# Weights stationary in blocks of 128x128 for the FFN's and experts' up-projections and the experts' Q and K

## The chip, the cores and the metric

One Trainium2 chip, eight cores. Each core runs the same program on its own two of the sixteen images; the cores exchange nothing. The metric is the device time of the slowest core in microseconds (us). The profile is one execution, told for its slowest core, core 0.

## The reference

A small vision tower in float32. Sixteen images of 96x96 are cut into 36 patches of 16x16, so each core has T = 72 tokens (two images), each of D = 256 features.

```
h  = tokenizer(patches)                        # W1, SiLU, W2
h  = norms and linear attention over qkv_w     # layer 0, 16 heads of 16
h  = h + w2(gelu(w1(norm(h)) + b1)) + b2       # layer-0 FFN, 256 -> 1024 -> 256
h  = h + MoE(norm(h))                          # 2 shared, 16 routed experts
h  = h + attention across the heads(norm(h))   # layer 1
x  = norm(h); gate = softmax(mean over tokens of x @ gate_w), the best 2 of 4
for e in 0..3:                                 # four encoder layers as experts
    q, k, v = split(x @ in_proj_w[e].T + in_proj_b[e])
    x1  = layernorm(x + softmax(q k / 4) v @ out_proj_w[e].T + ob)
    ff  = relu(x1 @ lin1_w[e].T + b1) @ lin2_w[e].T + b2    # 256 -> 1024 -> 256
    out += gate[e] * layernorm(x1 + ff)
out += h
```

## The kernel before

All weights stay in one SBUF tensor `w`, brought by one queue of SyncE in the order of use. Everything else is written out by hand, engine by engine; each engine works through its own list in order, and semaphores join the lists. TensorE's list (from L500) sets the order of the whole.

A matmul of TensorE has a stationary operand, which is loaded first, and a moving one, which streams through. In the kernel before, `project` (L506) makes the *tokens* stationary: for each of the C = 2 chunks of 128 features it loads 128x72 of `xt` and streams up to 512 columns of weights. The result has tokens on partitions. Where the next step needs features on partitions, ScalarE copies the product from PSUM to SBUF and `transpose_tokens` (L513) turns it on TensorE in blocks of 128 features, back into PSUM, where the reader adds the bias per feature.

**Layer-0 FFN** (L609 to L644; ScalarE L1028 to L1037). The bias of 1024 comes as two matmuls of a row of ones with `l0_b1` (L598, L609). Each of the two up-halves b (512 outputs, two matmuls) is copied to `ut` by ScalarE, transposed in four blocks, read with Gelu into `hid`, and `ffn_down` (L627) sums eight matmuls over it. The order interleaves: up 0, half of up 1, transposes 0, the rest of up 1, the residual, two down-matmuls, transposes 1, six down-matmuls.

**Experts' prelude** (L758 to L942). Expert 0's K and Q are projected apart (L909, L910), K copied by VectorE, Q by ScalarE, and transposed; the gate's logits, V of expert 0 and the scores follow. Expert 1's Q and K (`project_qk`, L761) come ahead of the first transposes of probabilities, expert 2's behind `project_out(0)`. On VectorE (from L1501) keys, scores' maximum, the mask of V (`values`, L1409), the gate's selection (`select`, L1242), and `norms` (L1460) stand one behind the other. A norm goes VectorE (sum, statistics), GpSimd (`root`, L435), VectorE (z), TensorE (`transpose_z1`), ScalarE (`affine1`, L1132: x1 in two chunks).

**Loop over the experts e** (L943 to L972), which runs expert e's FFN beside attention of expert n = e + 1: `up(e, 0)`, `up(e, 1)`, `transpose_probs(n)`, the eight transposes of the ups, `probs_values(n)`, and in `finish_attention` (L882) three down-matmuls, `transpose_out(n)`, Q and K of expert n + 2 or, at n = 2, V of n + 1; `project_out(n)`, V, `transpose_qk(n + 1)`, the other five down-matmuls, `transpose_z1(n)`, `scores(n + 1)`. So Q and K are projected two experts ahead. `probs_values(n)` waits for ScalarE's copy of the transposed probabilities (`probs_t`, L1116) and for `values(n)` on VectorE; that needs V copied by ScalarE (`copy_v`, L1144) and then spread by six transfers of SyncE's queue (L420 to L426). `up` waits for x1 chunk by chunk:

```python
for k in range(first, stop):
    pe.wait_ge(x1_ready, C * e + k + 1)
    product = nc.tensor.matmul(up_banks(e)[0][b][0:T, :], x1[:, k],
```

Relu with the bias reads the first half on VectorE (L1454), the second on ScalarE (L1156). `stay_warm` (L519) issues matmuls of zeros, 128x128 each, to keep TensorE occupied through the norms of the earlier layers.

## Time and profile before

| what | value |
|---|---|
| median of 3 runs, slowest core | 151.55 us (151.02 to 151.92) |
| span of the profiled execution, core 0 | 150.8 us |
| spans of the eight cores in it | 146.4 to 150.8 us |
| TensorE busy (PE), its weight loads (PEld) | 133.8 us, 80.2 us |
| VectorE (DVE), ScalarE (ACT), GpSimd (POOL) busy | 72.4, 48.3, 32.8 us |
| layer-0 FFN's first up-matmul | at 29.83 us |
| first up-matmul of experts 0, 1, 2, 3 | at 100.20, 114.52, 127.19, 138.65 us |

The profile gives no separate time for the profiled execution as a whole: its span runs from the first to the last instruction, and is 0.75 us under the median of the runs. A float32 matmul of the program stands as two records of the same shape in the trace, each with its own load; a transpose is one record. PE rows are matmuls, PEld rows the loads of their stationary operand. In a shape like `128*72 128x512`, 128*72 is the stationary operand and 128x512 the moving one. The end of a matmul record is modelled, so consecutive records overlap.

### The profile page before, as it was taken

Reading aid. Unit: us, or ns where it says so; the run is one execution under the profiler, and the core shown is the slowest. Engines: PE = TensorE matmul, PEld = TensorE weight load, DVE = VectorE, ACT = ScalarE, POOL = GpSimd, SP = SyncE. Lnnn points to the kernel's source line nnn. Section 1 sums busy time; section 2 is a strip of 40 time slices with the busy share of each in tenths; the row PEclk is TensorE's granted clock in tenths of the full one; section 3 lists DMA queues with packets and bytes.
Section 4 is the critical chain, followed back from the end, with each engine's and each line's share of the span. In section 5 each row is a group of like instructions: output and inputs, shape, how many; then the busy total and the mean of one; then the engine's idle time right before and its main releaser. Section 6 shows DMA issues by size and latency. Waiting matters only on the chain.

```text
span 150.8 us, 2130 instructions; the slowest of 8 cores (146.4 to 150.8 us)
## 1 busy us (share of the span) xinstructions
PE 133.8 (89%) x778; PEld 80.2 (53%) x778; DVE 72.4 (48%) x201; ACT 48.3 (32%) x126; POOL 32.8 (22%) x48
## 2 busy tenths in 40 slices
PE   5598897999899999896599897989999999999990
PEld 4254563536634665575378664434564565464350
DVE  0001653500574104498712667864467939945603
ACT  3001441352473341211220226245431832641320
POOL 8210200100100001246300490060014303501701
PEclk9999999999999999999956999999999999999998
DMA  4899999999999999999976000010001001000000
GB/s 114 157 289 337 323 348 328 341 342 341 337 289 294 347 335 356 341 299 349 339 168 147 26 0 0 14 49 0 0 0 52 11 2 49 10 0 4 0 0 20
DMA packets 7243, 25.47 MB, mean 169 GB/s; under 512 B 1317, under 2 KB 2425, under 8 KB 5881
## 3 DMA queue, kind: packets, MB, share of 16 engines
q1 hardware_dynamic: 6800, 25.11, 52.6%
q10 hardware_dynamic: 434, 0.24, 0.8%
q8 instruction: 6, 0.10, 0.2%
q14 instruction: 3, 0.02, 0.1%
HBM read 24.61 MB, written 0.07 MB: 164 GB/s over the span
## 4 chain that ended last, share of the span: by engine, by line
PE 59%; DVE 16%; issue 8%; DMA 6%; POOL 4%; SPq 3%; ACT 2%; POOLq 0%; DVEq 0%; ACTq 0%
PE f_bank L509 7%; PE a_bank L509 6%; PE a_bank L674 5%; PE f_bank L860 5%; DMA w<-in_weights 4%; PE f_bank L877 3%; PE a_bank L548 2%; SPq L426 2%; POOL rstd L438 2%; PE f_bank L526 2%; PE a_bank L630 2%; DMA w<-w 2%; PE a_bank L526 2%; PE s_bank L522 2%; PE s_bank L844 2%
## 5 line engine op out<-in xcount | busy, mean ns | idle before, releaser
L438 POOL TENSOR_TENSOR rstd<-var_eps,minus_half 72x1 f32<-72x1 f32 x14 | 8.1, 583 | 99.5 <-DVE var_eps L1220 93.9
L877 PE MATMUL f_bank<-w,hid 128*72 128x256 f32 x64 | 15.5, 382 | 0.0
L1218 DVE BATCH_NORM_STATS2 stats<-a_bank 72x6 f32<-72x256 f32 x4 | 1.7, 428 | 24.2 <-PE a_bank L674 8.4
L509 PE MATMUL a_bank<-w,xt 128*72 128x256 f32 (+1 forms) x40 | 12.8, 445 | 0.5 <-ACT xt L1026 0.5
L860 PE MATMUL f_bank<-w,x 128*72 128x512 f32 x24 | 11.0, 597 | 0.2 <-ACT x L1135 0.2
L509 PE MATMUL f_bank<-w,xt 128*72 128x512 f32 (+1 forms) x28 | 10.2, 505 | 0.9 <-DVE xt L1237 0.6
L877 PEld LDWEIGHTS f_bank<-w,hid 128*72 128x72 f32 x64 | 8.6, 143 | 3.8
L674 PE MATMUL a_bank<-w,scratch 128*72 128x256 f32 x36 | 8.3, 380 | 0.1
L509 PEld LDWEIGHTS a_bank<-w,xt 128*72 128x72 f32 x40 | 5.8, 153 | 4.4 <-issue 2.8
L548 PE MATMUL a_bank<-w,scratch 128*72 128x256 f32 x12 | 5.6, 640 | 2.6 <-DMA w<-in_weights 2.6
L993 ACT ACTIVATE z<-centred,rstd 72x128 f32<-72x128 f32 x5 | 2.0, 401 | 18.3 <-POOL rstd L438 18.3
L509 PEld LDWEIGHTS f_bank<-w,xt 128*72 128x72 f32 x28 | 3.8, 143 | 5.3 <-issue 4.2
L522 PE MATMUL s_bank<-zeros 128*128 128x128 f32 x36 | 6.5, 329 | 0.0
L860 PEld LDWEIGHTS f_bank<-w,x 128*72 128x72 f32 x24 | 3.1, 142 | 5.9 <-issue 5.0
L1135 ACT ACTIVATE x<-f_bank,bias 128x72 f32<-128x72 f32 x8 | 2.8, 407 | 10.4 <-PE f_bank L516 10.4
L674 PEld LDWEIGHTS a_bank<-w,scratch 128*72 128x72 f32 x36 | 4.9, 143 | 2.4 <-issue 0.2
L522 PEld LDWEIGHTS s_bank<-zeros 128*128 128x128 f32 x36 | 5.5, 227 | 0.3
L522 PEld LDWEIGHTS f_bank<-zeros 128*128 128x128 f32 x38 | 5.0, 195 | 1.0 <-issue 0.7
L526 PE MATMUL a_bank<-row,first_row 128*72 128x256 f32 (+2 forms) x16 | 5.4, 453 | 0.0
L1258 DVE COPY z<-a_bank 72x256 f32<-72x256 f32 x1 | 0.4, 421 | 10.4 <-PE a_bank L548 10.4
L548 PEld LDWEIGHTS a_bank<-w,scratch 128*72 128x72 f32 x12 | 2.6, 234 | 5.2 <-DMA scratch<-in_patches 3.7
L1114 ACT ACTIVATE scratch<-scratch 100x576 f32<-100x576 f32 x4 | 2.7, 681 | 7.0 <-DVE scratch L1438 7.0
(264 smaller groups left out, 260.3 us busy)
## 6 DMA issues: line engine op xcount, KB each, us to landing
w<-in_weights SPq DMA_DIRECT2D x10, 1024.0 KB, 25.2
w<-in_weights SPq DMA_DIRECT2D x6, 768.0 KB, 20.6
w<-in_weights SPq DMA_DIRECT2D x8, 512.0 KB, 16.8
w<-in_weights SPq DMA_DIRECT2D x12, 256.0 KB, 17.0
w<-in_residuals SPq DMA_DIRECT2D x1, 1440.0 KB
w<-w SPq DMA_DIRECT2D x18, 36.0 KB
kc<-in_constants SPq DMA_DIRECT2D x1, 279.0 KB, 7.6
scratch<-in_patches ACTq DMA_DIRECT2D x3, 72.0 KB, 6.1
```

Source lines behind the costliest of these rows:

```text
L426: sp.dma_start(v_copies[TOK * s:TOK * (s + 1), i], v_tok[toks_of[i]]).then_inc(ev_dma, 16)
L438: nc.gpsimd.tensor_tensor(rstd[:, n:n + 1], var_eps[:, n:n + 1], minus_half[:], ALU.pow).then_inc(rstd_ready, 1)
L509: last = nc.tensor.matmul(o, lhs[:, k], weight(name, k, n, cols), start=start and k == 0, stop=stop and k == kn - 1)
L522: nc.tensor.matmul(o[:, 0:P], zeros[:], zeros[:], start=True, stop=True)
L526: return nc.tensor.matmul(o, first_row[:, 0:o.shape[0]], row[:, rowat[name]][:, cols], start=True, stop=False)
L548: last = nc.tensor.matmul(a_bank[0][0:T, 0:D], xp[:, k], w[:, D * k:D * (k + 1)], start=k == 0, stop=k == KP - 1)
L630: last = nc.tensor.matmul(total, hid[:, k], weight("l0_down", k, D, slice(0, D)), start=False, stop=k == FB - 1)
L674: last = nc.tensor.matmul(total, act_t[:, e0 + j], weight(f"moe_down{g}", j, D, slice(0, D)), start=False, stop=e0 + j == MOE - 1)
L844: product = nc.tensor.matmul(o, ot[:, k], weight(f"e{e}_out", k, D, slice(0, D)), start=k == 0 and not last, stop=k == C - 1)
L860: product = nc.tensor.matmul(up_banks(e)[0][b][0:T, :], x1[:, k], weight(f"e{e}_up", k, FF, slice(BANK * b, BANK * (b + 1))), start=k == 0 ...
L877: product = nc.tensor.matmul(o, hid[:, k], weight(f"e{e}_down", k, D, slice(0, D)), start=k == 0 and not last, stop=k == FB - 1)
L1135: a.activation(x1[:, c], features(f_bank[2], c), ACT.Identity, scale=bc(f"e{e}_g1", c), bias=bc(f"e{e}_be1", c)).then_inc(x1_ready, 1)
```

## The change

The weights of the FFN's and the experts' up-projections, and of the experts' Q and K, become the stationary operand, in blocks of 128 input by 128 output features, and the 72 tokens move (`project_transposed`). The product has features on partitions, so the copies to `ut` and `qk` and the transposes behind them go. The bias of the layer-0 FFN is added per feature by ScalarE's Gelu, so its two bias matmuls go, and its 1024 values move from `rows` to `biases`. Each up-half is 8 matmuls in place of 2. `up` waits for both chunks of x1, the wait for the previous expert's FFN sum moves from the second up-half to the first down-matmul, and Q and K are projected one expert ahead rather than two, Q behind `transpose_out`, K behind `project_out`.

The diff, cut to its core (what is left out are names of semaphores and tensors, and where the host puts the bias):

```diff
+TILE = P
...
-    names = [("tok_b1", C), ("g1", C), ("be1", C), ("g2", C), ("be2", C)]
+    names = [("tok_b1", C), ("g1", C), ("be1", C), ("g2", C), ("be2", C), ("l0_b1", FB)]
...
-ROWS = {"tok_b2": D, "l0_qkv_b": 3 * D, "l0_out_b": D, "l0_b1": FF, "l0_b2": D, "l1_qkv_b": 3 * D, "l1_out_b": D,
+ROWS = {"tok_b2": D, "l0_qkv_b": 3 * D, "l0_out_b": D, "l0_b2": D, "l1_qkv_b": 3 * D, "l1_out_b": D,
...
-        def qk_banks(e):
-
-            return (f_bank[1], f_bank[0], f_bank[2]) if e == 1 else (a_bank[0], a_bank[1], a_bank[3])
-
-        def up_banks(e):
-
-            if e + 1 < EXPERTS:
-                return f_bank[0:2], (f_bank[2], f_bank[0])
-            return (a_bank[0], a_bank[2]), (f_bank[2], a_bank[1])
+        def q_bank(e):
+            return f_bank[0] if e == 1 else a_bank[1]
+
+        def k_bank(e):
+            return f_bank[2] if e == 1 else a_bank[3]
+
+        eup_bank = [f_bank[0], f_bank[2]]
...
+            def project_transposed(o, rhs, name, n, first, blocks):
+
+                for j in range(blocks):
+                    for k in range(C):
+                        for s in range(0, P, TILE):
+                            at = first + P * j + s
+                            last = nc.tensor.matmul(o[s:s + TILE, T * j:T * (j + 1)], weight(name, k, n, slice(at, at + TILE)),
+                                                    rhs[:, k], start=k == 0, stop=k == C - 1)
                 return last
...
-            add_bias(up_bank[0][0:T, :], "l0_b1", slice(0, BANK))
...
-            add_bias(up_bank[1][0:T, :], "l0_b1", slice(BANK, FF))
             stay_warm(f_bank[2], "norm1")
             norm_transposed()
...
-            def ffn_up(b, k):
-                last = nc.tensor.matmul(up_bank[b][0:T, :], xt[:, k], weight("l0_up", k, FF, slice(BANK * b, BANK * (b + 1))),
-                                        start=False, stop=k == C - 1)
-                if k == C - 1:
-                    last.then_inc(up_full, 1)
-
-            def ffn_transpose(b):
-                pe.wait_ge(up_copied, b + 1)
-                transpose_tokens([f_bank[2], f_bank[0]][b], ut[:, BANK * b:], FB // 2).then_inc(up_t_full, 1)
-
-            def ffn_down(first, stop):
-                for k in range(first, stop):
-                    pe.wait_ge(hid_ready, k // (FB // 2) + 1)
-                    last = nc.tensor.matmul(total, hid[:, k], weight("l0_down", k, D, slice(0, D)),
-                                            start=False, stop=k == FB - 1)
-                return last
-
-
-            for k in range(C):
-                ffn_up(0, k)
-            ffn_up(1, 0)
-            ffn_transpose(0)
-            ffn_up(1, 1)
+            for b in range(2):
+                project_transposed(up_bank[b], xt, "l0_up", FF, BANK * b, FB // 2).then_inc(up_full, 1)
             add_residual(total, h[:])
             wait_weight("l0_down")
-            ffn_down(0, 2)
-            ffn_transpose(1)
-            ffn_down(2, FB).then_inc(sum_full, 1)
+            for k in range(FB):
+                pe.wait_ge(hid_ready, k + 1)
+                last = nc.tensor.matmul(total, hid[:, k], weight("l0_down", k, D, slice(0, D)),
+                                        start=False, stop=k == FB - 1)
+            last.then_inc(sum_full, 1)
...
-            def project_qk(e):
+            def project_k(e):
                 wait_weight(f"e{e}_qkv")
-                project(qk_banks(e)[0][0:T, :], xt, f"e{e}_qkv", 3 * D, slice(0, 2 * D)).then_inc(eqk_full, 1)
+                project_transposed(k_bank(e), xt, f"e{e}_qkv", 3 * D, D, C).then_inc(k_full, 1)
+
+            def project_q(e):
+                wait_weight(f"e{e}_qkv")
+                project_transposed(q_bank(e), xt, f"e{e}_qkv", 3 * D, 0, C).then_inc(q_full, 1)
...
-            def transpose_qk(e):
-                pe.wait_ge(eqk_copied, e + 1)
-                _, q_t, k_t = qk_banks(e)
-                transpose_tokens(k_t, qk[:, D:]).then_inc(eqk_t_full, 1)
-                transpose_tokens(q_t, qk).then_inc(eqk_t_full, 1)
...
-            def up(e, b, first=0, stop=C):
+            def up(e, b):
                 wait_weight(f"e{e}_up")
-                if b and 0 < e < EXPERTS - 1:
-
-                    pe.wait_ge(ffn_taken, e)
-                for k in range(first, stop):
-                    pe.wait_ge(x1_ready, C * e + k + 1)
-                    product = nc.tensor.matmul(up_banks(e)[0][b][0:T, :], x1[:, k],
-                                               weight(f"e{e}_up", k, FF, slice(BANK * b, BANK * (b + 1))),
-                                               start=k == 0, stop=k == C - 1)
-                if stop == C:
-                    product.then_inc(eup_full, 1)
-
-            def transpose_up(e, b):
-                pe.wait_ge(eup_copied, 2 * e + b + 1)
-                transpose_tokens(up_banks(e)[1][b], ut[:, BANK * b:], FB // 2).then_inc(eup_t_full, 1)
+                pe.wait_ge(x1_ready, C * (e + 1))
+                project_transposed(eup_bank[b], x1, f"e{e}_up", FF, BANK * b, FB // 2).then_inc(eup_full, 1)
             def down(e, first, stop):
                 wait_weight(f"e{e}_down")
                 o, last = f_bank[1][0:T, 0:D], e == EXPERTS - 1
+                if e and first == 0 and not last:
+
+                    pe.wait_ge(ffn_taken, e)
                 for k in range(first, stop):
...
                     down(e, 0, 3)
                     transpose_out(n)
-                    if n + 2 < EXPERTS:
-                        project_qk(n + 2)
-                    else:
-                        project_v(n + 1)
+                    project_q(n + 1)
+                    project_v(n + 1)
                     project_out(n)
-                    if n + 2 < EXPERTS:
-                        project_v(n + 1)
-                    transpose_qk(n + 1)
+                    project_k(n + 1)
                     down(e, 3, FB)
                     transpose_z1(n)
                     scores(n + 1)
...
-            wait_weight("e0_qkv")
-            project(f_bank[2][0:T, 0:D], xt, "e0_qkv", 3 * D, slice(D, 2 * D)).then_inc(first_k_full, 1)
-            project(qk_banks(0)[0][0:T, 0:D], xt, "e0_qkv", 3 * D, slice(0, D)).then_inc(eqk_full, 1)
-            pe.wait_ge(first_k_copied, 1)
-            transpose_tokens(qk_banks(0)[2], qk[:, D:]).then_inc(eqk_t_full, 1)
+            project_k(0)
+            project_q(0)
             add_bias(f_bank[0][0:T, 0:EXPERTS], "gate_b")
             pe.wait_ge(means_ready, 1)
             for c in range(C):
                 last = nc.tensor.matmul(f_bank[0][0:T, 0:EXPERTS], xm_t[:, c].rearrange("p i t -> p (i t)"), gt[:, c],
                                         start=False, stop=c == C - 1)
             last.then_inc(logits_full, 1)
-            pe.wait_ge(eqk_copied, 1)
-            transpose_tokens(qk_banks(0)[1], qk).then_inc(eqk_t_full, 1)
             project_first_v(0)
             scores(0)
             project_first_v(1)
-            project_qk(1)
+            project_k(1)
             transpose_probs(0)
             probs_values(0)
             pe.wait_ge(gate_in, 1)
-            transpose_qk(1)
+            project_q(1)
             transpose_out(0)
             project_v(1)
             project_out(0)
-            project_qk(2)
             scores(1)
...
                 up(e, 0)
                 if e == 0:
-                    pe.wait_ge(eqk_copied, 3)
                     pe.wait_ge(gate_ready, 1)
                     nc.tensor.transpose(a_bank[0][0:EXPERTS, 0:T], gw[:], ident(tokens, T)).then_inc(gate_t_full, 1)
                 if n < EXPERTS:
...
                         pe.wait_ge(gate_t_ready, 1)
                         nc.tensor.matmul(base, gw_t[:], be2_rows[:], start=False, stop=True).then_inc(base_full, 1)
                     transpose_probs(n)
-                    transpose_up(e, 0)
-                    transpose_up(e, 1)
                     probs_values(n)
                     finish_attention(n, e)
                 else:
-                    up(e, 1, 0, 1)
-                    transpose_up(e, 0)
-                    up(e, 1, 1, C)
+                    up(e, 1)
                     pe.wait_ge(x1_b_ready, e + 1)
+                    pe.wait_ge(ffn_taken, e)
                     nc.tensor.matmul(f_bank[1][0:T, 0:D], ident(tokens, T), x1_b, start=True, stop=False)
-                    down(e, 0, 1)
-                    transpose_up(e, 1)
-                    down(e, 1, FB)
+                    down(e, 0, FB)
...
-                a.activation(ut[:, BANK * b:BANK * (b + 1)], [f_bank[1], a_bank[0]][b][0:T, :], ACT.Copy
-                             ).then_inc(up_copied, 1)
-                act_e.wait_ge(up_t_full, b + 1)
-                f = slice(FB // 2 * b, FB // 2 * (b + 1))
-                a.activation(hid[:, f].rearrange("p f t -> p (f t)"), [f_bank[2], f_bank[0]][b][:, 0:FB // 2 * T], ACT.Gelu
-                             ).then_inc(hid_ready, 1)
+                for j in range(FB // 2):
+                    k = FB // 2 * b + j
+                    a.activation(hid[:, k], features([f_bank[1], a_bank[0]][b], j), ACT.Gelu, bias=bc("l0_b1", k)
+                                 ).then_inc(hid_ready, 1)
...
-                act_e.wait_ge(eqk_t_full, 2 * e + 2)
+                act_e.wait_ge(q_full, e + 1)
                 if e == 0:
                     act_e.wait_ge(pads_zero, 2)
                 for c in range(C):
-                    a.activation(qt[:, c, 0:T], features(qk_banks(e)[1], c), ACT.Identity, bias=bc(f"e{e}_bq", c)
+                    a.activation(qt[:, c, 0:T], features(q_bank(e), c), ACT.Identity, bias=bc(f"e{e}_bq", c)
...
-            def copy_qk(e):
-                act_e.wait_ge(eqk_full, e + 1)
-
-                act_e.wait_ge(eqk_t_full, 2 * e)
-                a.activation(qk[:], qk_banks(e)[0][0:T, :], ACT.Copy).then_inc(eqk_copied, 1)
...
-            def up_copy(e, b):
-                act_e.wait_ge(eup_full, 2 * e + b + 1)
-                a.activation(ut[:, BANK * b:BANK * (b + 1)], up_banks(e)[0][b][0:T, :], ACT.Copy
-                             ).then_inc(eup_copied, 1)
-
             def relus(e):
-                act_e.wait_ge(eup_t_full, 2 * e + 2)
+                act_e.wait_ge(eup_full, 2 * e + 2)
...
                     queries(n + 1)
-                if n + 2 < EXPERTS:
-                    copy_qk(n + 2)
                 affine1(n)
...
-            act_e.wait_ge(eqk_full, 1)
-            a.activation(qk[:, 0:D], qk_banks(0)[0][0:T, 0:D], ACT.Copy).then_inc(eqk_copied, 1)
             queries(0)
             exponentials(0)
             probs_t(0)
-            copy_qk(1)
...
-            copy_qk(2)
             for e in range(EXPERTS):
                 n = e + 1
                 if n < EXPERTS:
                     exponentials(n)
-                up_copy(e, 0)
                 if e == 0:
                     act_e.wait_ge(gate_t_full, 1)
                     a.activation(gw_t[:], a_bank[0][0:EXPERTS, 0:T], ACT.Copy).then_inc(gate_t_ready, 1)
-                up_copy(e, 1)
...
-                dve.wait_ge(eqk_t_full, 2 * e + 1)
+                dve.wait_ge(k_full, e + 1)
                 for c in range(C):
-                    kt = qk_banks(e)[2][:, T * c:T * (c + 1)]
+                    kt = k_bank(e)[:, T * c:T * (c + 1)]
...
-                dve.wait_ge(eup_t_full, 2 * e + 1)
+                dve.wait_ge(eup_full, 2 * e + 1)
                 for j in range(FB // 2):
-                    v.tensor_scalar(hid[:, j], up_banks(e)[1][0][:, T * j:T * (j + 1)], bc(f"e{e}_b1", j),
+                    v.tensor_scalar(hid[:, j], eup_bank[0][:, T * j:T * (j + 1)], bc(f"e{e}_b1", j),
...
-            dve.wait_ge(first_k_full, 1)
-            v.tensor_copy(qk[:, D:], f_bank[2][0:T, 0:D]).then_inc(first_k_copied, 1)
```

## Rows read from the trace of the kernel before

**Rows 1.** The page: busy time of the engines, and TensorE's granted clock in 40 slices.
```profile
PE 133.8 (89%) x778; PEld 80.2 (53%) x778; DVE 72.4 (48%) x201; ACT 48.3 (32%) x126; POOL 32.8 (22%) x48
...
PEclk9999999999999999999956999999999999999998
```
**Rows 2.** Instructions in order of time, TensorE: start us, us, engine, line, operation.
```profile
81.75 1.95 PE L522 MATMUL f_bank<-zeros 128*128 128x128 f32 x16
...
86.56 0.40 PE L916 MATMUL f_bank<-gt,xm_t 128*72 128x4 f32 x4
...
107.78 1.88 PE L509 MATMUL a_bank<-w,xt 128*72 128x512 f32 x4
...
111.22 0.29 PE L516 MATMUL s_bank<-kc,qk 72*128 72x72 f32 x2
111.35 0.29 PE L516 MATMUL a_bank<-kc,qk 72*128 72x72 f32 x2
111.47 2.32 PE L877 MATMUL f_bank<-w,hid 128*72 128x256 f32 x10
```
**Rows 3.** Groups by line and shape: busy us, mean ns of one record | idle before.
```profile
L877 PE MATMUL f_bank<-w,hid 128*72 128x256 f32 x64 | 15.5, 382 | 0.0
...
L509 PE MATMUL f_bank<-w,xt 128*72 128x512 f32 x16 | 7.2, 594 | 0.0
...
L522 PE MATMUL f_bank<-zeros 128*128 128x128 f32 x38 | 4.9, 275 | 0.0
...
L916 PE MATMUL f_bank<-gt,xm_t 128*72 128x4 f32 x4 | 0.4, 206 | 0.0
...
L522 PEld LDWEIGHTS f_bank<-zeros 128*128 128x128 f32 x38 | 5.0, 195 | 1.0 <-issue 0.7
...
L509 PEld LDWEIGHTS f_bank<-w,xt 128*72 128x72 f32 x28 | 3.8, 143 | 5.3 <-issue 4.2 <-DVE xt L1240 0.5
...
L516 PEld LDWEIGHTS f_bank<-kc,ut 72*128 72x128 f32 x36 | 3.0, 142 | 1.7 <-ACT ut L1153 0.7 <-ACT ut L1032 0.7
```
**Rows 4.** TensorE in order of time, layer-0 FFN, first up-projection.
```profile
29.83 1.91 PE L618 MATMUL f_bank<-w,xt 128*72 128x512 f32 x4
```
**Rows 5.** The chain that ended last, in order of time, prelude of the experts.
```profile
84.55 1.08 PE f_bank L509 x4
...
88.27 0.65 PE s_bank L800 x16
```
**Rows 6.** VectorE in order of time, prelude: keys, then the norm's last step.
```profile
94.40 0.94 DVE L1429 SCALAR_TENSOR_TENSOR scratch<-f_bank,bias,kc 128x288 f32<-128x288 f32 x2
...
98.80 0.41 DVE L1224 TENSOR_SCALAR z<-w,mv,rstd 72x256 f32<-72x256 f32 x1 [0.73 <-POOL rstd L438]
```
**Rows 7.** TensorE in order of time, prelude: expert 2's Q and K.
```profile
96.38 1.88 PE L509 MATMUL a_bank<-w,xt 128*72 128x512 f32 x4
```
**Rows 8.** TensorE in order of time, expert 1; [idle before <- what ended it].
```profile
114.52 3.64 PE L860 MATMUL f_bank<-w,x 128*72 128x512 f32 x8
118.00 0.68 PE L810 MATMUL a_bank<-kc,scratch 100*108 100x100 f32 x6
...
119.69 0.67 PE L825 MATMUL a_bank<-scratch 108*36 108x48 f32 x24 [0.37 <-DVE scratch L1420]
...
123.80 2.32 PE L877 MATMUL f_bank<-w,hid 128*72 128x256 f32 x10
126.25 0.35 PE L516 MATMUL f_bank<-kc,z 72*128 72x72 f32 x2
```
**Rows 9.** ScalarE in order of time, expert 1: both chunks of x1, four Relus.
```profile
113.97 0.71 ACT L1135 ACTIVATE x<-f_bank,bias 128x72 f32<-128x72 f32 x2 [1.27 <-PE f_bank L516]
...
119.36 0.95 ACT L1159 ACTIVATE hid<-f_bank,bias 128x72 f32<-128x72 f32 x4
```
**Rows 10.** TensorE in order of time, prelude: probabilities' transposes, then products with V.
```profile
91.52 0.68 PE L810 MATMUL a_bank<-kc,scratch 100*108 100x100 f32 x6
92.71 0.67 PE L825 MATMUL a_bank<-scratch 108*36 108x48 f32 x24 [0.51 <-ACT scratch L1118]
```

More of the change, by code:

```diff
@@ L297, in build_tower @@
         sum_full = sem("sum_full")
[L298 removed]
+        up_full, hid_ready = sem("up_full"), sem("hid_ready")
         var_ready, rstd_ready = sem("var_ready"), sem("rstd_ready")
@@ L330, in build_tower @@
             sem(n) for n in ("gate_t_full", "gate_t_ready", "base_full", "base_ready"))
-        first_k_full, first_k_copied = sem("first_k_full"), sem("first_k_copied")
-        eqk_full, eqk_copied, ev_full, ev_ready = (sem(n) for n in ("eqk_full", "eqk_copied", "ev_full", "ev_ready"))
+        ev_full, ev_ready = sem("ev_full"), sem("ev_ready")
         ev_copied, ev_dma = sem("ev_copied"), sem("ev_dma")
-        eqk_t_full, q_ready, k_ready = sem("eqk_t_full"), sem("q_ready"), sem("k_ready")
+        k_full, q_full, q_ready, k_ready = sem("k_full"), sem("q_full"), sem("q_ready"), sem("k_ready")
         scores_full, scores_in, exp_ready, p_t_full, p_t_ready = (
@@ L339, in build_tower @@
             sem(n) for n in ("attn_full", "z1_ready", "z1_t_full", "x1_ready", "x1_b_ready"))
-        eup_full, eup_copied, eup_t_full, relu_act, relu_dve = (
-            sem(n) for n in ("eup_full", "eup_copied", "eup_t_full", "relu_act", "relu_dve"))
+        eup_full, relu_act, relu_dve = (sem(n) for n in ("eup_full", "relu_act", "relu_dve"))
         gain2_gated, ffn_full, ffn_taken, ffn_centred, acc_ready, out_dma = (
@@ L511, in project @@
                 return last
+            def project_transposed(o, rhs, name, n, first, blocks):
[5 more added lines that the diff above has]
+                                                    rhs[:, k], start=k == 0, stop=k == C - 1)
+                return last
             def transpose_tokens(o, src, n=C):
@@ L1149, in copy_v @@
                 a.activation(v_tok, a_bank[2][0:T, 0:D], ACT.Copy).then_inc(ev_copied, 1)
-            def up_copy(e, b):
-                act_e.wait_ge(eup_full, 2 * e + b + 1)
-                a.activation(ut[:, BANK * b:BANK * (b + 1)], up_banks(e)[0][b][0:T, :], ACT.Copy
-                             ).then_inc(eup_copied, 1)
             def relus(e):
-                act_e.wait_ge(eup_t_full, 2 * e + 2)
+                act_e.wait_ge(eup_full, 2 * e + 2)
                 for j in range(FB // 2):
-                    a.activation(hid[:, FB // 2 + j], features(up_banks(e)[1][1], j), ACT.Relu, bias=bc(f"e{e}_b1", FB // 2 + j)
+                    a.activation(hid[:, FB // 2 + j], features(eup_bank[1], j), ACT.Relu, bias=bc(f"e{e}_b1", FB // 2 + j)
                                  ).then_inc(relu_act, 1)
@@ L1567 @@
     vectors = {"tok_b1": a["L0_tok_b1"], "g1": a["L0_attn_g1"], "be1": a["L0_attn_be1"],
-               "g2": a["L0_attn_g2"], "be2": a["L0_attn_be2"]}
+               "g2": a["L0_attn_g2"], "be2": a["L0_attn_be2"], "l0_b1": a["L0_attn_b1"]}
     for e in range(EXPERTS):
```

4 lines of the change are left out of this document (1 added, 3 removed).

## The prediction, made before the changed kernel was run

> **What bounds the kernel now.** I read the page first, then TensorE's rows in order of time, then, wherever TensorE paused, the chain of waits and the rows of VectorE and ScalarE. The page says that TensorE is busy 89% of the span, and that it was granted the full one of its two clock levels (2.4 GHz) but for two slices in the middle, in the attention over heads, with about half [rows 1]. So the question is what each new matmul costs on TensorE, and where TensorE was waiting anyway. A matmul here is two records, a transpose one. The pitch of records, (busy time less one record's duration) over (count less one), is 429 ns for 512 moving columns, (1.88 - 0.594) / 3, and 215 ns for 256, (2.32 - 0.382) / 9; four transposes with 72 moving columns pass in 111.47 - 111.22 = 0.25 us, 63 ns each [rows 2, 3]. These are bound by the stream: 256 more columns cost 214 ns, 0.83 each, and the load of the next weights hides.
>
> The layer-0 FFN and the experts are TensorE-bound: in expert 1, all the way from its up-projection at 114.52 to the next norm's transposes at 126.25, the rows mark one wait, 0.37 us [rows 8]. The prelude ahead of expert 0 is not: VectorE runs keys, the gate's selection, the attention sum and the norm one after another from 94.40 to 99.21 [rows 6], and the chain of waits goes through it. TensorE projects expert 2's Q and K at 96.38 in that shadow [rows 7].
>
> **The price of the new form.** An up-half (512 outputs) was 2 matmuls, 4 records of 429 ns, 1.72 us. It becomes 4 blocks x 2 chunks x 2 = 16 records, each with 72 moving columns and a load of 128 columns. No such record is in the trace. From below, the pitch is 63 ns (the transposes, whose stream is as long); from above it is load and stream one after the other, 112 + 63 = 175. The nearest rows are the 16 warming records with 128 loaded and 128 moving columns: (1.95 - 0.275) / 15 = 112 ns [rows 2, 3]. Is that load or stream? Streams take about 2 ns on top of 0.83 a column, which would give 109. The gate's records, 72 loaded and only 4 moving, can't be bound by the stream and come every (0.40 - 0.206) / 3 = 65 ns: 72 x 0.83 = 60 and 5 more. The warming records fit the same, 128 x 0.83 + 5 = 112, and the recorded durations of the loads, 143 ns for 72 columns and 195 for 128 [rows 3], differ by about as much. So I take **112 ns**, bound by the load: 1.79 us for an up-half, 0.07 more than before, and 1.79 for an expert's Q and K (16 records) against 1.72.
>
> The Trainium skill (TensorE: Matmul & The Clock Gate, "LDWEIGHTS (loading the stationary operand)") speaks against this change: a load takes its column count over 1.2 GHz whatever moves, so 128 columns cost 107 ns for a stream of 72. With that as the pitch the sum below would come out about 1.0 us lower; no row here has such a pitch.
>
> What goes from TensorE: 4 transposes per up-half (0.25 us) and 4 per expert's Q and K (0.25).
>
> **The sum, stage by stage, on the profiled core** (minus is earlier).
>
> Layer-0 FFN, from 29.83 [rows 4]. TensorE runs through. 32 x 112 = 3.58 take the place of 8 x 429 = 3.43, and 8 transposes, 0.50, go: **-0.35**. The eight Gelus on ScalarE follow their half: four such reads take 0.95 [rows 9] and some 0.3 from the matmul's end, within the other half's 1.79; the second four have the residual's 0.43 and four down-matmuls, 1.72, ahead of them. The bias matmuls that go ran while VectorE divided and normalised: nothing won. The shorter memset and the longer bias transfer lie beside the first weight loads.
>
> Prelude. From the first matmul at 84.55 to the scores at 88.27 [rows 5] came K and Q, copies, transposes, gate and the first V. Now: K 0.9, Q 0.9, gate 0.4 (6 x 65), V 0.86 (4 x 215), 0.2 of fill and change of mode, so scores about 0.4 sooner; expert 1's Q and K no longer hold the next transposes either, so **-0.45**, and VectorE's chain moves by that. Expert 2's Q and K (1.72) leave this place, but they lay in VectorE's shadow: **0**. Then a new wait: the first up-matmul used to start on the first chunk of x1, now on both. ScalarE's two chunks take 0.71 together [rows 9], the second ends 0.31 after the first: **+0.31**. Expert 0 starts at -0.14.
>
> Expert 0. Ups, 32 records and a fill: +0.17. Here the ups' transposes are *not* won: they stood between the transposes of the probabilities and the products with V, which wait for ScalarE's copy in any case. Where nothing stood between, in the prelude, that took 92.71 - 91.52 = 1.19 us [rows 10]. Q, V, output, K (0.9 + 0.86 + 0.86 + 0.9) replace Q and K, output, V, transposes (1.72 + 0.86 + 0.86 + 0.25): -0.17. Both chunks for the next: +0.31. Expert 1 starts at **+0.17**.
>
> Expert 1. Ups +0.17. The products with V started 118.00 to 119.69, 1.69 us, after the probabilities' transposes, being late for the copies of V that go through the DMA queue [rows 8]. V now comes after Q alone, 1.76 us behind the attention output's transposes where it was 3.44 for expert 2: some 1.7 earlier, so only the 1.2 for ScalarE is left: -0.45. Then the dear part: every expert's Q and K moved back, and expert 3's are now projected *here*, not during expert 0, whose place expert 2's took. The total is the same, but the 1.72 that were free in the prelude are now in a TensorE-bound place: 1.79 less 0.25 of transposes, **+1.53**. That work hides VectorE's norm, for which TensorE stood about 0.29 (126.25 - 123.80 - 10 x 0.215) [rows 8]. Both chunks: +0.27. Expert 2 starts at **+1.40**.
>
> Expert 2: ups +0.17, ScalarE without its two copies ahead -0.10, both chunks +0.31: +1.78. Expert 3 has no probabilities to hide behind, so its 8 transposes are won: +0.15 - 0.50 - 0.04 of waits on copies, **+1.39** at the last matmul. Norm and store behind it stay. The wait for the previous expert's FFN sum moves from the second up-half to the down-projection, later by the products with V; VectorE has that sum microseconds before, and what queues behind it, the down-matmuls, needs VectorE's Relu anyhow. The first Relus on VectorE stay behind the V products' mask in its queue, as before.
>
> With the FFN's -0.35: **+1.0 us**. The profiled span is 150.8; the median of the runs, 151.55, is 0.75 above it, which I carry over: **152.5 us**. 0.5%, 0.76 us, is about what a measurement of this kernel can tell from no change; the forecast is slower by a little more. On the path stand about 208 of the new records (FFN 32, first Q and K 16, ups 128, experts 2 and 3 32), so a nanosecond of pitch is 0.21 us.
>
> **Rivals.**
> (a) *No change: the bare load.* The 5 ns on top may come from streams that fill the slot; with short ones the loads could run end to end at 0.83 x 128 = 107: 208 x 5 = 1.0 less, **151.5**. Against it: the gate's streams were shorter still and paid the 5. 0.24. (The Trainium skill's sentence above, read as a pitch, gives the same.)
> (b) *Faster: loads as cheap as the transposes'*, which also load 128 columns and come every 63 ns [rows 2]. Each record would save 49 ns: FFN 1.5, prelude 0.75, expert 0 2.2, expert 3 1.5; in experts 1 and 2 VectorE's sums and V's mask, which now end just ahead, would bind, and about 1.1 is won: 7 us, **145.5**. At a pitch below 107 the change is no loss, below 103 it is faster. Against it: the transposes' loads are recorded at 142 ns, the plain ones of 128 columns at 195 [rows 3]. With pitches half-way, 0.13.
> (c) *Much slower: the clock.* With 72 columns in a pitch of 112 ns TensorE streams half the time, and might be granted the lower level, as after its long wait in the middle. Two slices of 3.77 us at 0.5 and 0.6 [rows 1] cost 3.4 us: **156**. Against it: probabilities' transposes and products with V are as thin and had the full clock. 0.05.
> (d) *Load and stream in series*, 175 ns: 208 x 63 = 13 more, **165**. The warming and the gate's records both overlap. 0.03.
>
> The rest, 0.55, is the forecast, with a range of its own of 151.7 to 153.6. For eight in ten the range takes in (a) and the upper edge of (b); above, one more wait that I haven't seen, such as Relu or mask late in two experts by 0.4. It leaves out most of (b), (c) and (d): 150.2 to 154.3. Faster by over 0.5%: (b), 0.13. Within: (a) and the forecast's lower part, 0.24 + 0.10. Slower: 0.53.
>
> **What the profile after would show.** The new records every 112 ns, loads back to back, 1.8 us per half; in experts 0 to 2 TensorE idle some 0.5 us for the probabilities' copy, where the ups' transposes stood; 0.2 to 0.3 us of wait for the second chunk ahead of each expert; over 1 us of idle TensorE beside VectorE's selection; expert 1 longer by 1.2 us, expert 3 and the FFN shorter by nearly 0.4 each. A pitch under 105 ns, or an expert 1 that isn't longer, would prove me wrong.

## The result, and the profile after

The changed kernel takes **160.59 us** (median of 4 runs, 159.75 to 162.91); the kernel before, run beside it, 151.74 (4 runs, 151.02 to 152.46): ratio 1.057 [1.050, 1.065]. Forecast were 152.5 and at most 154.3. (Ratios here and below leave out executions in which one die ran over 1% longer than the other at a lower clock, or which took over 1.5% more than the fastest of the same kernel, so that they can differ from the quotient of the medians.) The profiled execution is the one of 162.91 us, with a span of 160.6; its mean granted clock over the eight cores, 0.925, is like that of the other three, 0.913 to 0.926.

The page, which answers to [rows 1]: engines' busy time, and TensorE's granted clock in 40 slices.

```profile
PE 139.5 (87%) x882; PEld 102.3 (64%) x882; DVE 72.0 (45%) x200; ACT 41.9 (26%) x118; POOL 32.0 (20%) x48
...
PEclk9999975556999999999969999555589999999999
```

Before, the clock fell once, in slices 21 and 22, in the attention over heads. Now it falls twice more, in slices 6 to 10 (ahead of and in the layer-0 FFN) and 26 to 30 (expert 0), and TensorE is "busy" there almost twice as long with the same work, at 1.2 GHz. The page is that of the slowest core, 6; the cores differ widely (149.9 to 160.6 us). Two of them, by the view of stretches: around the FFN's bias matmuls of old, in the prelude, in expert 0. Behind the busy times stand the granted clock, the DMA share and GB/s.

```profile
core 6: us, PE busy (x) PEld busy (x) DVE busy (x) ACT busy (x) POOL busy (x), PEclk, DMA share, GB/s
20.00:28.00 8.00, 6.12 (x26) 4.25 (x27) 3.03 (x11) 1.54 (x6) 0.55 (x1) 0.61 1.00 345
88.00:96.00 8.00, 6.96 (x83) 5.67 (x82) 5.13 (x13) 2.27 (x8) 4.58 (x5) 1.00 0.00 0
96.00:118.00 22.00, 19.60 (x113) 15.08 (x112) 8.67 (x28) 5.18 (x18) 2.60 (x4) 0.61 0.04 12
...
core 7: us, PE busy (x) PEld busy (x) DVE busy (x) ACT busy (x) POOL busy (x), PEclk, DMA share, GB/s
20.00:28.00 8.00, 5.38 (x39) 4.08 (x40) 2.97 (x10) 2.45 (x5) 0.55 (x1) 1.00 1.01 336
88.00:96.00 8.00, 6.42 (x63) 4.64 (x61) 5.13 (x18) 2.16 (x8) 2.62 (x2) 0.79 0.02 7
96.00:118.00 22.00, 19.49 (x192) 16.14 (x193) 14.17 (x37) 7.62 (x25) 5.69 (x9) 1.00 0.06 19
```

Core 7 kept the full level in expert 0 and so shows what the plan costs. TensorE in order of time, answering to [rows 7, 8, 10]:

```profile
96.78 0.34 PE L524 MATMUL f_bank<-kc,z 72*128 72x72 f32 x2 [1.27 <-DVE z L1163]
...
98.02 1.98 PE L517 MATMUL f_bank<-x,w 128*128 128x72 f32 x16 [0.46 <-ACT x L1093]
...
99.90 1.95 PE L517 MATMUL f_bank<-x,w 128*128 128x72 f32 x16
...
103.59 0.67 PE L810 MATMUL a_bank<-scratch 108*36 108x48 f32 x24 [0.51 <-ACT scratch L1076]
104.20 1.52 PE L853 MATMUL f_bank<-w,hid 128*72 128x256 f32 x6
...
112.52 3.76 PE L517 MATMUL f_bank<-x,w 128*128 128x72 f32 x32 [0.25 <-ACT x L1093]
...
117.31 0.67 PE L810 MATMUL a_bank<-scratch 108*36 108x48 f32 x24 [0.51 <-DVE scratch L1359]
...
126.32 3.76 PE L517 MATMUL f_bank<-x,w 128*128 128x72 f32 x32 [0.24 <-ACT x L1093]
...
138.07 3.76 PE L517 MATMUL f_bank<-x,w 128*128 128x72 f32 x32 [0.47 <-ACT x L1093]
```

The pitch of the new record is (3.76 - 0.276) / 31 = 112 ns, as forecast. The reader sees every wait that was forecast: 0.51 for the copy of the probabilities in place of the ups' transposes, 0.24 to 0.47 for the second chunk of x1 (0.2 to 0.3 had been forecast), over a microsecond (1.27) beside VectorE's selection and norm. Expert 0 takes 112.52 - 98.02 = 14.5 us. On core 6 the same instructions:

```profile
101.90 3.66 PE L517 MATMUL f_bank<-x,w 128*128 128x72 f32 x16
...
105.47 3.62 PE L517 MATMUL f_bank<-x,w 128*128 128x72 f32 x16
...
112.70 2.83 PE L853 MATMUL f_bank<-w,hid 128*72 128x256 f32 x6
...
123.28 1.98 PE L517 MATMUL f_bank<-x,w 128*128 128x72 f32 x16 [0.25 <-ACT x L1093]
```

Sixteen records take 3.62 for 1.95 and six down-matmuls 2.83 for 1.52, little better than half speed; the last row, the first half of expert 1's ups, is back at the full level. Expert 0 takes 21.4 us here, 20.5 to 20.7 on cores 2, 3 and 4, 14.4 to 14.5 on the other four.

### The profile page after: what moved, and what is told of

It is laid out like the page before. It is cut to its first block, busy times and chain, and to the rows that moved or that the text cites. A ratio compares the mean times of both kernels' runs of the same rounds, so it can differ in the third digit from the quotient of the medians.

```text
span 160.6 us, 2323 instructions; the slowest of 8 cores (149.9 to 160.6 us)
## 1 busy us (share of the span) xinstructions
PE 139.5 (87%) x882; PEld 102.3 (64%) x882; DVE 72.0 (45%) x200; ACT 41.9 (26%) x118; POOL 32.0 (20%) x48
## 4 chain that ended last, share of the span: by engine, by line
PE 61%; DVE 18%; issue 8%; POOL 4%; DMA 4%; ACT 3%; POOLq 0%; ACTq 0%; DVEq 0%
PE f_bank L517 9%; PE f_bank L853 6%; PE f_bank L507 5%; PE a_bank L661 5%; PE a_bank L507 5%; PE a_bank L517 4%; DMA scratch<-in_patches 4%; PE a_bank L629 3%; POOL rstd L436 3%; PE a_bank L810 2%; PE s_bank L517 2%; PE s_bank L829 2%; DVE stats L1157 2%; PE s_bank L530 2%; PE a_bank L556 2%
## 5 line engine op out<-in xcount | busy, mean ns | idle before, releaser
L517 PEld LDWEIGHTS f_bank<-x,w 128*128 128x128 f32 x128 | 18.0, 227 | 2.7 <-issue 2.7
L517 PE MATMUL f_bank<-x,w 128*128 128x72 f32 x128 | 18.5, 312 | 1.0 <-ACT x L1093 1.0
L507 PE MATMUL a_bank<-w,xt 128*72 128x256 f32 x28 | 8.7, 441 | 0.5 <-ACT xt L986 0.5
L507 PE MATMUL f_bank<-w,xt 128*72 128x512 f32 (+1 forms) x20 | 7.3, 510 | 0.6 <-DVE xt L1176 0.6
L517 PE MATMUL a_bank<-xt,w 128*128 128x72 f32 x40 | 7.6, 361 | 0.0
L517 PEld LDWEIGHTS a_bank<-xt,w 128*128 128x128 f32 x40 | 7.3, 277 | 0.0
L1389 DVE TENSOR_TENSOR on<-a_bank,mx 36x256 f32<-36x256 f32 x8 | 3.4, 422 | 7.3 <-PE a_bank L810 7.0
L517 PEld LDWEIGHTS f_bank<-xt,w 128*128 128x128 f32 x32 | 5.6, 261 | 0.5 <-issue 0.4
L530 PE MATMUL f_bank<-zeros 128*128 128x128 f32 x38 | 5.7, 306 | 0.0
L517 PE MATMUL f_bank<-xt,w 128*128 128x72 f32 x32 | 5.6, 345 | 0.0
## 6 DMA issues: line engine op xcount, KB each, us to landing
w<-in_weights SPq DMA_DIRECT2D x12, 256.0 KB, 16.9
```

The costliest lines, as they stand in the source:

```text
L507: last = nc.tensor.matmul(o, lhs[:, k], weight(name, k, n, cols), start=start and k == 0, stop=stop and k == kn - 1)
L517: last = nc.tensor.matmul(o[s:s + TILE, T * j:T * (j + 1)], weight(name, k, n, slice(at, at + TILE)), rhs[:, k], start=k == 0, stop=k == C ...
L530: nc.tensor.matmul(o[:, 0:P], zeros[:], zeros[:], start=True, stop=True)
L1389: v.tensor_tensor(on[r].rearrange("p (n d) -> p n d", d=HD), a_bank[2][r, 0:D].rearrange("p (n d) -> p n d", d=HD), mx[r].unsqueeze(2).to_ ...
```

## The experiments

Two theories. **Theory 1 (cover):** the bias matmuls and expert 2's Q and K, wide streams, stood where TensorE otherwise waits; without them it waits and transposes, and the clock falls. **Theory 2 (thin records):** a new record streams 72 columns, 60 of its 112 ns, and so loses the clock by itself. For each run the table gives the time, the kernel before beside it, the ratio (none where too few executions are left for one), and the granted clock of cores 0 to 7 in the profiled execution, in the three stretches above.

| kernel | us / before | ratio | 20 to 28 us | 88 to 96 us | 96 to 118 us |
|---|---|---|---|---|---|
| before | 151.55 | | all 1.00 | all 1.00 | all 1.00 |
| changed | 160.59 / 151.74 | 1.057 [1.050, 1.065] | .79 x6, .61, 1.00 | .79 .79 .97 .83 .79 .79 1.00 .79 | 1.00 1.00 .62 .67 .69 1.00 .61 1.00 |
| cover_ffn | 159.43 / 152.89 | 1.044 [1.038, 1.050] | all 1.00 | 1.00 .79 .86 1.00 .59 .97 .88 1.00 | .61 .69 .66 .69 .69 .62 .65 1.00 |
| cover_qk | 155.56 / 152.89 | | 1.00 .79 1.00 .79 x5 | all 1.00 | .92, 1.00 x7 |
| cover_both | 155.61 / 152.89 | 1.018 [1.010, 1.027] | all 1.00 | all 1.00 | .92 1.00 .92 .92 .77 1.00 .92 1.00 |
| qk_alone | 154.63 / 152.89 | 1.013 [1.005, 1.020] | all 1.00 | 1.00 .79 .79 .84 .79 .58 .87 1.00 | .92 1.00 1.00 .90 .92 1.00 .97 .92 |
| ups_alone | 158.66 / 154.0 | 1.033 [1.010, 1.057] | all 1.00 | all 1.00 | 1.00 x4, .77 1.00 .92 .77 |
| ffn_alone | 154.43 / 154.0 | 1.011 [1.003, 1.018] | .79 .79 1.00 x4, .79 1.00 | all 1.00 | 1.00 .92 1.00 x6 |
| wide0 | 154.5 / 154.0 | 1.014 [1.000, 1.029] | all 1.00 | .82, 1.00 x7 | .99 1.00 .92 1.00 x5 |
| thick | 154.84 / 152.87 | 1.014 [1.008, 1.019] | all .79 | 1.00 .94 1.00 x6 | 1.00 .87 1.00 .92 .85 .92 1.00 .92 |
| thick_both | 153.26 / 152.87 | | all 1.00 | all 1.00 | all 1.00 |
| best | 152.37 / 154.0 | 1.001 [0.995, 1.007] | all 1.00 | all 1.00 | all 1.00 |
| best2 | 152.53 / 152.87 | 0.990 [0.985, 0.995] | all 1.00 | .79 1.00 .79 1.00 x3, .79 1.00 | all 1.00 |
| best3 | 152.57 / 153.04 | 0.987 [0.979, 0.995] | all 1.00 | .84, 1.00 x4, .79 1.00 1.00 | .98, 1.00 x7 |

Each row of clocks is one execution. Over all executions and cores the mean granted clock is 0.921 for the changed kernel, 0.934 for cover_ffn, 0.967 for cover_both, 0.956 for thick, 0.976 for thick_both and 0.974 for the kernel before beside these last two, so the profiled executions tell no other story. The kernel before may lose more than its profile shows: a core's mean goes down to 0.943 in some of its executions, for 0.964 at least in the profiled one, and no profile says where.

**Stand-ins for the lost streams, in the changed kernel.** Their results are read by nobody.

```
+ matmul(up_bank[0][0:T], first_row[:, 0:T], row[:, 0:BANK])      # cover_ffn, cover_both: where the bias
+ matmul(up_bank[1][0:T], first_row[:, 0:T], row[:, BANK:FF])     # matmuls stood, behind y_full and l0_out
+ matmul(f_bank[1][0:T, 0:D], xt[:, 0], e1_qkv columns 0:D)       # cover_qk, cover_both: behind project_k(1)
+ project(a_bank[0][0:T], xt, "e2_qkv", columns 0:2 * D)          #   behind project_out(0)
```

> The changed kernel, with the two bias matmuls of the layer-0 FFN (128x72 stationary, 512 moving) issued again in their old places, their results unused. Theory 1 (cover): the clock falls near 22 us because wide streams that ran in TensorE's waits are gone; with them back no core falls to the lower level between 20 and 40 us, and the FFN from norm to norm takes 10.5 us on every core (10.9 before, 10.5 to 16 in the changed kernel); the falls at 90 to 117 us stay, and the time comes to about 158. Theory 2 (thin records): the clock falls because the new records stream half the time; then the fall near 22 us stays or moves into the up-projection, and the time stays near 160.6.

> The changed kernel, with wide matmuls in the experts' prelude whose results are unused: one of 256 moving columns behind expert 1's K, and expert 2's Q and K (two matmuls of 512) behind the first output projection, where they stood before. Theory 1 (cover): no core falls to the lower level between 85 and 120 us, expert 0 takes 14.5 us on every core (14.3 before; 14.5 to 21.4 in the changed kernel), time about 154 to 155, as the fall near 22 us stays. Theory 2 (thin records): expert 0 with its thin up-projections still falls on several cores and takes 20 us or more there; time 158 or more.

> Both sets of unused wide matmuls together in the changed kernel. Theory 1 (cover): granted clock as in the kernel before (0.96 to 0.99), time 152.5 plus or minus 1, what the prediction worked out without the clock. Theory 2 (thin records): clock under 0.94 on most cores, time over 156.

Each stand-in takes away the fall behind its own place. The bias matmuls' place on core 0, in the changed kernel and with the stand-in:

```profile
19.91 0.68 PE L602 MATMUL f_bank<-scratch,xt 128*64 128x136 f32 x8 [0.38 <-DVE scratch L1227]
21.62 0.39 PE L608 MATMUL a_bank<-kc,scratch 100*128 100x100 f32 x2 [1.03 <-DVE scratch L1235]
22.54 1.95 PE L507 MATMUL a_bank<-w,xt 128*72 128x256 f32 x4 [0.53 <-ACT xt L986]
```

```profile
21.05 0.68 PE L602 MATMUL f_bank<-scratch,xt 128*64 128x136 f32 x8 [0.38 <-DVE scratch L1229]
21.66 1.08 PE L606 MATMUL f_bank<-row,first_row 128*72 128x512 f32 x2
22.76 0.39 PE L609 MATMUL a_bank<-kc,scratch 100*128 100x100 f32 x2
23.68 1.05 PE L507 MATMUL a_bank<-w,xt 128*72 128x256 f32 x4 [0.53 <-ACT xt L988]
```

In the first, TensorE waits 1.03 us, and the output projection then takes 1.95 for 1.05: the clock has fallen already, ahead of any new record. With cover_qk one core still falls in expert 0, with both stand-ins five, and the time, 155.61, lies between what the two theories gave: theory 1 isn't all.

**One part of the change alone, on the kernel before.** qk_alone has K and Q in the new form and order, wide ups; ups_alone the experts' ups; ffn_alone the layer-0 FFN, bias matmuls gone.

```
- project_qk, copy_qk, transpose_qk;  qk_alone: + project_k(e), project_q(e), one expert ahead
- up(e, b) wide, up_copy, transpose_up;  ups_alone: + project_transposed(eup_bank[b], x1, ...)
- add_bias x2, ffn_up, ffn_transpose;  ffn_alone: + project_transposed(up_bank[b], xt, "l0_up", ...)
```

> The kernel before, with only the experts' Q and K in the new form and order; FFN and up-projections wide as before, with their copies and transposes. Theory 1 (cover): the wide Q and K matmuls are gone from the prelude's waits, so the clock falls there, between 85 and 100 us, on several cores, and expert 0 takes longer although its up-projections are wide; nothing falls near 22 us; time 154 to 157. Theory 2 (thin records): few thin records are left, so the clock stays as before and the time is the one without the clock, about 152.5 (Q and K 0.45 sooner in the prelude, 1.5 more in expert 1).

> The kernel before, with only the experts' up-projections in the new form; queries and keys, and with them all that TensorE did in its waits, stay as they were, and so does the layer-0 FFN. The sum of the prediction for these parts alone, without a change of clock: 32 records of 112 ns and a fill for 8 of 429 ns, +0.17 in each of four experts; both chunks of x1 instead of one, about +0.3 four times; the ups' transposes won in expert 3 alone, -0.5: +1.3 us. Theory 1 (the clock fell because wide streams in TensorE's waits are gone): expert 0 keeps the full clock on all cores, and the time is +1.0 to +1.5 us. Theory 2 (the thin records lower the clock themselves): falls in expert 0, behind 97 us, on several cores, and more than +2 us.

> The kernel before, with only the layer-0 FFN's up-projection in the new form, and the two bias matmuls gone with nothing in their place. Without a change of clock -0.35 us. Theory 1: a fall of the clock near 22 us on most cores, that begins ahead of the new records; from norm to norm 12 to 16 us on those cores in place of 10.9, and the time +0.5 to +2 us. Theory 2: a fall, if any, begins behind the first new records, near 27 us. Nothing falls in the experts by either.

Moving Q and K costs the clock in the prelude or behind it on every core, with the ups wide: theory 1, though the few new records in the prelude are thin as well. The ups alone, with the wide streams in place, lose it in expert 0 on three cores: theory 2, though the ups' own transposes are gone too and leave the wait for the probabilities' copy bare. On two of the three the fall begins 1.5 to 1.8 us into the ups, ahead of that wait. The sum in that expectation, +1.3, was too high: where the clock held, expert 0's first up to the last matmul came to 46.4 us for 46.0 to 46.2, and expert 1 took 12.6 as before; why it hid its longer ups was not pursued. In ffn_alone the clock fell at 22 to 24 us on three cores only, and near 29 us, among the new records, on two more (from norm to norm 13.8 us there, 10.5 where it held). Core 1 fell once more at 99.5, in expert 0, which is as before in this kernel; neither theory had that. So either theory accounts for a part of the cores.

**Expert 0's ups wide again,** with copies and transposes, in cover_both:

```
  def up(e, b):
+     if e == 0: wide matmuls and copies as before
```

> The changed kernel with both stand-ins for the lost streams (the FFN's and those for expert 2's queries and keys), and with expert 0's up-projection wide as before, with its copies and transposes. By the sum of the prediction about +0.8 us over the kernel before, if the clock holds everywhere. Theory 2 (expert 0's thin up-projection starts the falls that were left behind 98 us): these falls are gone on all cores, ratio 1.003 to 1.008. Theory 1 alone (still too little stream ahead of expert 0): they stay on some cores, ratio 1.012 to 1.02.

Behind 98 us no core falls; core 2 falls at 97.7, ahead of its ups, and core 0 at 93.2. Expert 0 takes 14.4 us on seven cores. The ratio's interval is too wide for either number.

**The same records, more columns.** The direct test of theory 2: nothing is taken away or put in a wait, each new record only moves 56 columns more.

```
- matmul(o[:, T * j:T * (j + 1)], weight block, rhs[:, k])
+ matmul(o[:, P * j:P * (j + 1)], weight block, rhs flat [:, T * k:T * k + P])   # xt, x1: a third chunk of zeros behind
```

> The changed kernel, in which each new record moves 128 columns in place of 72: the 72 of the tokens and 56 behind them, whose results nobody reads. By the warming records (128 loaded, 128 moving, 112 ns) the pitch should stay at 112 to 113 ns, so that TensorE's plan keeps its length, and the gaps and lost stand-ins are those of the changed kernel. Theory 2 (the new records lower the clock because TensorE streams only half of each pitch): the long falls in expert 0 go or become short, expert 0 takes 14.5 to 16 us on every core in place of 20 to 21 on half of them, and the time is 4 to 6 us below the changed kernel's, 153 to 157. Theory 1 (only the wide streams lost from the waits count): falls and time as in the changed kernel, 158 to 162. By both, the fall near 22 us, ahead of the first new record, stays on most cores.

> The same 128 moving columns, and both stand-ins (the FFN's two 512-wide matmuls, and those for expert 2's queries and keys). If waits and thin records together are all that lowered the clock, no core has a fall outside the attention over heads, and the time is what the sum of the prediction gave without the clock, about +1.0 us: ratio 1.004 to 1.010. If something else of the change costs time, it is above 1.012.

TensorE in order of time, core 0 of thick, where the clock held:

```profile
96.67 2.02 PE L522 MATMUL f_bank<-x,w 128*128 128x128 f32 x16 [0.46 <-ACT x L1103]
...
98.59 1.99 PE L522 MATMUL f_bank<-x,w 128*128 128x128 f32 x16
```

56 columns more lengthen a half by 0.04 us, and the kernel becomes 5.75 us *faster* than the changed one. Expert 0 takes 14.7 to 17.3 us where it took up to 21.4 (17.3 on two cores is above what was expected); its falls, on five cores, begin at 95.1 to 97.6, around the waits ahead of the ups, and are over by 102.8, where the changed kernel's ended at 111.7 to 117.4. The one near 22 us is there on all eight cores. With the stand-ins as well, no core loses the clock outside the attention over heads and the last 1.3 us:

```profile
core 0: us, PE busy (x) PEld busy (x) DVE busy (x) ACT busy (x) POOL busy (x), PEclk, DMA share, GB/s
20.00:28.00 8.00, 6.89 (x42) 4.12 (x41) 3.45 (x12) 2.56 (x6) 0.55 (x1) 1.00 1.00 331
88.00:96.00 8.00, 6.26 (x60) 3.73 (x55) 6.79 (x20) 1.65 (x6) 1.75 (x3) 1.00 0.06 16
96.00:118.00 22.00, 20.26 (x195) 16.59 (x194) 14.20 (x38) 7.84 (x25) 5.25 (x8) 1.00 0.06 16
```

The time says less than the clock: 153.26 for 152.87 beside it, in a spread of 152.00 to 155.59, neither bears out nor refutes the ratio expected. So both theories hold. Lost cover starts falls: the one near 22 us goes with the FFN's stand-ins and stays with wider records. Thin streams start them too (between 88 and 96 us seven cores fell in the changed kernel and one in thick; in expert 0 five in cover_both and none in thick_both) and keep the clock down once it has fallen. With both mended, the loss of clock is gone.

**The new form in part.** It stays only where it shortens TensorE's work on the path, with cover kept. best: FFN with its two stand-ins, first K and Q, expert 3's ups; best2: without expert 3; best3: best2 with 128 moving columns.

> The kernel before, with the new form only where the runs so far show that it saves work of TensorE on the path: the layer-0 FFN (two 512-wide matmuls into an unused place kept where the bias matmuls stood), the first expert's keys and queries, and expert 3's up-projection. All other up-projections, queries and keys as before, in their old places. By the measured stages: FFN -0.4, start of the experts -0.4, expert 3 -0.4: -1.2 us, 0.8% faster. Theory 1: no new fall of the clock. Theory 2: a fall behind the new records in the FFN or in expert 3, and no gain.

> The kernel before with the new form in the layer-0 FFN (with the two 512-wide matmuls kept as stand-ins) and for the first expert's keys and queries alone; expert 3's up-projection is wide again, since it gives back in the wait for both chunks of x1 (0.35) most of what it saves (0.5). By the measured stages -0.4 and -0.5: -0.9 us, ratio 0.992 to 0.996. If the clock falls in the FFN or behind the first keys and queries: 1.00 or above.

> The kernel before with the new form in the layer-0 FFN (and its two stand-ins) and for the first expert's keys and queries, as in the run before, but with 128 moving columns in the new records. The pitch stays 112, so the undisturbed stages are those of the run before: FFN -0.4, start of the experts -0.4 to -0.5. Theory 2 (thin records): the short falls near 92 us that three cores had in the run before, and the one that began at 97 or not at all, are gone on all cores, and the time is 0.9 us or a little more under the kernel before, ratio 0.987 to 0.995, with no core above 149.5. Theory 1 alone: falls near 92 us stay on some cores, ratio 0.99 to 0.998.

best keeps the clock everywhere, and still its ratio can't be told from 1. It saves 0.4 in the FFN, 0.4 to 0.5 ahead of the experts on five cores (on the others VectorE comes late: last section) and 0.45 in expert 3. It gives back 0.3 in expert 2 (both chunks) and 0.3 in expert 1, where z comes 0.3 late behind a pause of VectorE of 0.25 that the profile puts to "issue"; what that is stays open. Where VectorE isn't late that makes some -0.7 for the -1.2 expected. Expert 1 is as long in best2 and best3 (12.85 for 12.5), so that their stages come to about -0.5. By the ratio they are about 1% faster than the kernel before, but it rests on 5 of 12 and 2 of 7 executions; by the medians they gain 0.3 and 0.5 us, as the stages do. A gain of 1% isn't shown. best3's expectation that the falls near 92 us go was wrong: two cores kept them. There VectorE came late (last section), and TensorE waited, with records that were no longer thin. Core 6 of best2, which fell at 91.9:

```profile
89.63 0.44 PE L526 MATMUL f_bank<-kc,qk 72*128 72x72 f32 x4
91.43 0.39 PE L823 MATMUL s_bank<-kc,on 100*128 100x100 f32 x2 [1.36 <-DVE on L1433]
91.66 1.70 PE L509 MATMUL a_bank<-w,xt 128*72 128x256 f32 x4
```

## Why the prediction was wrong

**The sum was right, for a clock that holds.** thick_both has every instruction of the change at the full level. Its stages against the kernel before's: from norm to norm around the FFN 10.5 for 10.9, -0.4 (forecast -0.35); from the next norm to expert 0's ups 16.0 to 16.3 for 16.3 to 16.5 on the cores without the collision of the last section (17.3 and 17.7 on two others, which the sum did not have), -0.2 (-0.14); expert 0 14.7 for 14.3, +0.4 (+0.31); expert 1 13.9 for 12.5 to 12.7, +1.4 (+1.23); expert 2 11.8 for 11.5, +0.3 (+0.38); expert 3 7.3 for 7.7, -0.4 (-0.39). Together, before rounding, +1.0, as forecast; core 7 of the changed kernel, at the full level, has 14.5, 13.8, 11.75 and 7.3 in the four experts. Pitch, waits and the dear move of expert 3's Q and K into a TensorE-bound place came as said. Rivals (a), (b) and (d), all on the pitch, fell with it. The 107 ns for a load of 128 columns, an estimate by what the Trainium skill (TensorE: Matmul & The Clock Gate, "LDWEIGHTS (loading the stationary operand)") states, were seen as a pitch in no run: it was 112 to 116 here.

**What failed is the term for the clock: the sum put it at nothing, and rival (c) gave it 0.05 and 3.4 us.** Three sentences carried that.

"The bias matmuls that go ran while VectorE divided and normalised: nothing won." Their time was free, their stream was not: without them TensorE's wait of 1.03 us stands bare and the clock falls on seven cores. On most that costs some 0.9 us (on core 0 from 13.8 to 26.4, from one norm's transposes to the next, 12.6 for 11.6 to 11.7 before); on core 6 the fall went on through the whole FFN, 16.0 us for 10.5.

"Expert 2's Q and K (1.72) leave this place, but they lay in VectorE's shadow: **0**." By the same error: in qk_alone, where this move stands alone, the clock falls on every core between 89 and 103 us, on top of the 1.2 us in expert 1 that were counted.

"Against it: probabilities' transposes and products with V are as thin and had the full clock." Those are stretches of 0.7 us between wide matmuls. The ups are 3.76 us of thin records, and in expert 0 they begin behind waits. The fall was also mis-sized. 3.4 is the clock lost in the two slices in the attention over heads, not the time: there warming matmuls take 3.2 of core 0's 6.8 us at the lower level, and in the kernel before the core with the shortest fall, 3.4 us, and one with the longest, 10.2, took 22.35 and 24.24 us from norm to norm. In expert 0 TensorE works all the time, and each core that falls loses 6 to 7 us. The time is that of the slowest of eight cores, so one is enough; the median is 7.8 above what the sum gives (160.59 - 151.74 - 1.0). Which cores fall differs between executions; what decides that stays open.

The Trainium skill (same page, "HAM oscillation — how this bites in real kernels") describes a clock that falls again and again in a product with few rows, whose matmuls are short beside its waits for DMA, and advises to order the work so that it isn't broken by waits, or to pad the rows. It comes near this change and was not weighed. Here the waits are for VectorE and ScalarE, and what was padded is the moving side: 56 columns took the time from 160.59 to 154.84.

## What to carry to other kernels

A matmul that costs nothing by the chain of waits may still hold TensorE's clock: before removing or moving one, look at what else TensorE streams in that stretch, and cost the stretch behind it at the lower level on the slowest core. Where stationary blocks are loaded for few moving columns and the load sets the pitch, further columns that nobody reads cost little (112 ns with 72 and 114 to 116 with 128 here). They gained 5.75 us where the clock had fallen, and nothing that can be told where it had been held by cover (best2 and best3: 152.53 and 152.57).

## What was not expected of the hardware

A subtraction of VectorE on 72x4 numbers, ahead of the experts' gate, took 0.23 us on some cores and up to 2.43 on others, in the kernel before too (up to 1.61). VectorE in order of time, cores 0 and 1 of thick_both:

```profile
86.58 2.42 DVE L1464 TENSOR_SCALAR gw<-lg,top 72x4 f32<-72x4 f32 x1
...
88.71 0.45 DVE L1464 TENSOR_SCALAR gw<-lg,top 72x4 f32<-72x4 f32 x1
```

and GpSimd in order of time, the same cores:

```profile
86.63 2.34 POOL L484 TENSOR_TENSOR w<-w 72x1024 f32<-72x1024 f32 x1
...
86.36 2.78 POOL L483 TENSOR_TENSOR w<-z,w 72x256 f32<-72x256 f32 x4 [5.32 <-DMA w<-in_residuals]
```

VectorE's ends with GpSimd's products: 89.00 and 88.97, 89.16 and 89.14. On core 0 it begins while an earlier product, one of four from 83.89 to 86.67, still runs. The Trainium skill (SBUF — State Buffer, "Who interferes with whom") says that a tensor-scalar operation can take a pair of ports that GpSimd shares, and that whoever comes second is blocked for the whole of the other's instruction; these rows agree with it. The products start when the residuals' rows have landed by DMA, so which instruction they meet, if any, differs from core to core. In the kernel before it cost little: expert 0's ups came 16.9 us after the norm on core 1, with 1.61 here, and 16.3 to 16.5 on the others. In the shorter prelude VectorE is earlier and meets them on its own path: 17.7 us on core 0 of thick_both for 16.0 to 16.3, 17.5 on core 4 of best, where the next such operation took 1.90, and 16.8 and 16.9 on its cores 0 and 7, where it took 1.2. In best2 and best3 all five cores that fell near 92 us had 1.85 or more in this row (a sixth, with 2.17, kept the clock). No run moved GpSimd's products, so what they cost in time is read from these rows alone.
